# Nodes laid out partition by partition: one index order for all node tables of a two-layer graph network

### Which function is being tuned?

```python
h = relu(layernorm(x))
e = relu(concat([edge_attr, h[src], h[dst]]) @ We1 + be1)
e = relu(e @ We2 + be2) @ We3 + be3
agg = segment_sum(e, dst)
x = x + (relu(relu(concat([h, agg]) @ Wn1 + bn1) @ Wn2 + bn2) @ Wn3 + bn3)
h = relu(layernorm(x))
q = softmax(h[src] @ u - h[dst] @ u + c)
for m in range(8):
    y = y + segment_sum(q[:, m:m+1] * h[dst] * weight, src) @ w[m]
x = x + y + b
```

### Which lines change?

- The node order becomes n = 25 * partition + block, so each partition holds 25 consecutive nodes and each node array moves in 125 pieces.
- x is loaded ahead of the indices. The index cast moves into the first normalisation; the copies of the transposed indices are reordered, and those of the weights come after the flag that chooses the windowed path.
- Side A of all blocks is computed and copied ahead of side B, each in its own half of ab; the flag's transpose stands between them. The edge loads of the first four groups are issued ahead of B's store.
- The node features, logits and lists share one tile of full rows, and are stored in two transfers of whole rows instead of three of parts.
- sT and yT keep node order in their columns, so the matmuls and transposes that take one block read them with a step of 25 elements.
- The running degree sums are formed within each partition first and then across partitions.

```diff
-        hv = sb("hv", [P, NB, HV])
...
-        ab = sb("ab", [P, NB, 2 * D])
-        sm = sb("sm", [LANES, TG, NB, DC])
+        ab = sb("ab", [P, 2, NB, D])
+        smf = sb("sm", [LANES, NB * HW])
...
+        tab_a, tab_b = ab[:, 0], ab[:, 1]
+        abf = ab[:].rearrange("p h b f -> p (h b f)")
+        sq = tab_a
+        sT_of = sT[:].rearrange("c (p b) -> c b p", b=NB)
         yT = sT[0:D, :]
-        smf = sm[:].rearrange("p q b f -> p (q b f)")
+        yT_of = yT.rearrange("c (p b) -> c b p", b=NB)
...
+        rows = smf[:].rearrange("p (b f) -> p b f", b=NB)
+        lists = rows[:, :, HV:HW]
+        hv = rows[0:P, :, 0:HV]
...
-        nodes = "(b p) f -> p b f"
+        nodes = "(p b) f -> p b f"
...
+            sp.dma_start(x[:], a["x"].rearrange(nodes, p=P)).then_inc(x_in, 16)
             sp.dma_start(rawi[:, 0], a["src"].rearrange("(c q p) -> q c p", q=IC, p=P)).then_inc(idx_in, 16)
...
-            done_act(sp, ("ab", NCH - 1))
-            sp.dma_start(tA.rearrange(nodes, p=P), ab[:, :, 0:D]).then_inc(tA_out, 16)
+            done_act(sp, ("a", NOC - 1))
+            sp.dma_start(tA.rearrange(nodes, p=P), tab_a).then_inc(tA_out, 16)
...
+                for j in range(RB):
+                    edges0w(0, j)
                 sp.wait_ge(b_split, PARTS)
-                sp.dma_start(tB3.rearrange("(b p k) f -> p b (k f)", p=P, k=PARTS),
+                sp.dma_start(tB3.rearrange("(p b k) f -> p b (k f)", p=P, k=PARTS),
                              b_parts.rearrange("p b k f -> p b (k f)")).then_inc(b_out, 16)
...
-            sp.dma_start(tH[:, HV:HW].rearrange(nodes, p=P), lists[0:P]).then_inc(lists_out, 16)
             for half, chunks in HALVES:
                 b0, b1 = blocks_in(chunks)
                 done_dve(sp, ("u", half))
-                sp.dma_start(tH[b0 * P:b1 * P, 0:HV].rearrange(nodes, p=P), hv[:, b0:b1, :]).then_inc(hv_out, 16)
+                sp.dma_start(tH.rearrange(nodes, p=P)[:, b0:b1, :], rows[0:P, b0:b1, :]).then_inc(hv_out, 16)
             sp.wait_ge(u_split, 2 * PARTS - 1)
-            sp.dma_start(tU3.rearrange("(b p k) m -> p b (k m)", p=P, k=PARTS),
+            sp.dma_start(tU3.rearrange("(p b k) m -> p b (k m)", p=P, k=PARTS),
                          u_parts[:].rearrange("p b k m -> p b (k m)")).then_inc(u_out, 16)
...
-                sp.dma_start(out[b0 * P:b1 * P, :].rearrange(nodes, p=P), h[:, b0:b1, :]).then_inc(y_out, 16)
+                sp.dma_start(out.rearrange(nodes, p=P)[:, b0:b1, :], h[:, b0:b1, :]).then_inc(y_out, 16)
...
-            for c in range(NCH):
-                b = chunk_blocks(c)
-                done_pe(act, ("ab", c))
-                act.copy(ab[:, b[0]:b[-1] + 1, :], bank[c % 2][0:P, 0:len(b) * 2 * D].rearrange(
-                    "p (b f) -> p b f", f=2 * D)).then_inc(act_step, 1)
+            for n, (s, c) in enumerate(TABLES):
+                b0, b1 = out_blocks(c)
+                done_pe(act, (s, c))
+                act.copy((tab_a, tab_b)[s == "b"][:, b0:b1, :], bank[n % 2][0:P, 0:(b1 - b0) * D].rearrange(
+                    "p (b f) -> p b f", f=D)).then_inc(act_step, 1)
...
-                    act.copy(sT[:, lo:hi], bank[c % 2][0:DC, 0:hi - lo]).then_inc(sum_act, 1)
+                    act.copy(sT_of[:, b[0]:b[-1] + 1, :], bank[c % 2][0:DC, 0:hi - lo].rearrange(
+                        "c (b p) -> c b p", p=P)).then_inc(sum_act, 1)
...
+            def raw_floats():
+                dve.wait_ge(idx_in, 48)
+                step(dve.tensor_copy(raw[:, 0:2], rawi))
+                done_dve(dve, "rawf")
...
+            layer_norm("", 0, NB, h[:], raw_floats)
+
+            def turned(k):
                 what, half = k // 2, k % 2
                 lo, hi = (0, 6 * IC) if half == 0 else (6 * IC, NT)
                 done_pe(dve, ("turn", k))
-                t = (src_i, dst_i, wgt)[what]
-                tf = (src_f, dst_f, wgt)[what]
-                step(dve.tensor_copy(t[:, lo:hi], bank[2 + k][0:P, 0:hi - lo]))
-                if what == 2:
-                    done_dve(dve, ("turned", k))
-                step(dve.tensor_copy(tf[:, lo:hi], bank[2 + k][0:P, 0:hi - lo]))
+                step(dve.tensor_copy((src_i, dst_i, wgt)[what][:, lo:hi], bank[2 + k][0:P, 0:hi - lo]))
+                if what < 2:
+                    step(dve.tensor_copy((src_f, dst_f)[what][:, lo:hi], bank[2 + k][0:P, 0:hi - lo]))
+
+            for k in (2, 3, 0, 1):
+                turned(k)
...
+            for k in (4, 5):
+                turned(k)
...
-                of_b = ab[:, :, D:2 * D]
-                done_act(dve, ("ab", NCH - 1))
+                of_b = tab_b
+                done_act(dve, ("b", NOC - 1))
...
+            def node_table(n, s, c):
+                if n >= 2:
+                    done_act(pe, TABLES[n - 2])
+                b0, b1 = out_blocks(c)
+                for b in range(b0, b1):
+                    last = pe.matmul(bank[n % 2][0:P, (b - b0) * D:(b - b0 + 1) * D], hT[:, b * P:(b + 1) * P],
+                                     w_ab[:, 0:D] if s == "a" else w_ab[:, D:2 * D], start=True, stop=True)
                 last.then_inc(pe_step, 1)
 
-            pe.transpose(bank[5][0:D, 0:DC], w3[:], ident[0:DC, 0:DC]).then_inc(pe_step, 1)
-            done_act(pe, "w3T")
-            pe.matmul(bank[6][0:DC, 0:D], XT[0:D, 0, 0:DC], wn1a[:], start=True, stop=True).then_inc(pe_step, 1)
-
+            for n, (s, c) in enumerate(TABLES[0:NOC]):
+                node_table(n, s, c)
             pe.wait_ge(win_dve, WIN_SPAN[0])
             pe.transpose(bank[4][0:1, 0:P], span[:, 0:1], ident[0:P, 0:P]).then_inc(win_pe, 1)
 
+            for n, (s, c) in enumerate(TABLES[NOC:]):
+                node_table(NOC + n, s, c)
...
-                    last = pe.matmul(bank[7][0:P, b:b + 1], sT[:, b * P:(b + 1) * P], ident[0:DC, D:DC],
+                    last = pe.matmul(bank[7][0:P, b:b + 1], sT_of[:, b, :], ident[0:DC, D:DC],
...
-                    pe.matmul(bank[c % 2][0:D, 0:hi - lo], w3[:], sT[:, lo:hi], start=False, stop=True
+                    pe.matmul(bank[c % 2][0:D, 0:hi - lo], w3[:], sT_of[:, chunk_blocks(c)[0]:chunk_blocks(c)[-1] + 1, :],
+                              start=False, stop=True
...
-                        last = pe.transpose(bank[1 + c][0:P, (b - b0) * D:(b - b0 + 1) * D], yT[:, b * P:(b + 1) * P],
+                        last = pe.transpose(bank[1 + c][0:P, (b - b0) * D:(b - b0 + 1) * D], yT_of[:, b, :],
```

More of the change, by code:

```diff
@@ L128, in build_gnn @@
         deg_up = sb("deg_up", [P, 2, NB])
+        upto = sb("upto", [P, 3])
         start_i = sb("start_i", [LANES, NB], I32)
@@ L144, in build_gnn @@
         nT2 = sb("nT2", [DC, N])
-        ab = sb("ab", [P, NB, 2 * D])
-        sm = sb("sm", [LANES, TG, NB, DC])
+        ab = sb("ab", [P, 2, NB, D])
+        smf = sb("sm", [LANES, NB * HW])
         urow = sb("urow", [P, NB, M])
-        sq = ab[:, :, 0:D]
+        tab_a, tab_b = ab[:, 0], ab[:, 1]
+        abf = ab[:].rearrange("p h b f -> p (h b f)")
+        sq = tab_a
+        sT_of = sT[:].rearrange("c (p b) -> c b p", b=NB)
         yT = sT[0:D, :]
-        smf = sm[:].rearrange("p q b f -> p (q b f)")
+        yT_of = yT.rearrange("c (p b) -> c b p", b=NB)
+        sm = smf[:, 0:TG * NB * DC].rearrange("p (q b f) -> p q b f", q=TG, b=NB)
         raw = smf[0:IC, 0:3 * NIC * P].rearrange("p (k c e) -> p k c e", k=3, e=P)
-        rawi = ab[0:IC].rearrange("p b f -> p (b f)")[:, 0:2 * NIC * P].bitcast(I32).rearrange(
+        rawi = abf[0:IC, 0:2 * NIC * P].bitcast(I32).rearrange(
             "p (k c e) -> p k c e", k=2, e=P)
-        lists = smf[:, 0:NB * 2 * LL].rearrange("p (b f) -> p b f", b=NB)
+        rows = smf[:].rearrange("p (b f) -> p b f", b=NB)
+        lists = rows[:, :, HV:HW]
+        hv = rows[0:P, :, 0:HV]
         X = sb("X", [128, RB, TG, 2 * D])
@@ L193, in build_gnn @@
         Z = sb("Z", [P, 2, TG, ZC])
-        zrow = ab[:].rearrange("p b f -> p (b f)")[:, 0:2 * ZC].rearrange("p (j f) -> p j f", j=2)
+        zrow = abf[:, 0:2 * ZC].rearrange("p (j f) -> p j f", j=2)
         Zf = Z[:].rearrange("p j q f -> p (j q f)")
@@ L197, in build_gnn @@
         key_w = Zf[0:IC, 0:2 * NIC * P].rearrange("p (c e t) -> p c e t", e=P, t=2)
-        key_raw = hv[0:IC].rearrange("p b f -> p (b f)")[:, 0:NIC * P].rearrange("p (c e) -> p c e", e=P)
+        key_raw = found[0:IC].rearrange("p n t -> p (n t)")[:, 0:NIC * P].rearrange("p (c e) -> p c e", e=P)
         b_parts = G[0:P].rearrange("p j q f -> p (j q f)").bitcast(BF16)[:, 0:NB * PARTS * D].rearrange(
@@ L244, in build_gnn @@
         deg_pe, deg_dve, start_ready = sem("deg_pe"), sem("deg_dve"), sem("start_ready")
-        lists_in, lists_out = sem("lists_in"), sem("lists_out")
+        lists_in = sem("lists_in")
         yT_zero = sem("yT_zero")
@@ L295, in build_gnn @@
         LN = ("mean", "xc", "sq", "var", "rstd", "norm", "relu")
-        dv.add("rawf", *((n, "") for n in LN), "neg_u", "w_ex")
-        for k in range(6):
```

(111 more changed lines are left out.)

### Where does the old version spend its time?

One profiled execution on the slowest core, in us unless ns is written; L12 is line 12 of the kernel. 1 busy time (PEld: TensorE's weight loads), 2 busy tenths in 40 slices (PEclk: granted clock), 3 DMA queues, 4 the chain that ended last, 5 costly groups with the idle time before them and its releaser, 6 DMA issues.

```text
span 2379.8 us, 53485 instructions
## 1 busy us (share of the span) xinstructions
PE 1681.6 (71%) x9991; PEld 1176.9 (49%) x9991; DVE 1423.2 (60%) x6162; ACT 556.3 (23%) x1978; POOL 1625.9 (68%) x1700
## 2 busy tenths in 40 slices
PE   4698898988998898889845555555555555555654
PEld 3365555555555555556434444444444444444544
DVE  5344444444444444443358888888888888888885
ACT  2233333333333333332111111111111111111110
POOL 2677777777777777774446767676676766767673
PEclk7789999899989989998555555555555555555555
DMA  2544444444444444442243333333333333333332
GB/s 64 114 99 101 97 94 101 97 96 101 95 98 98 98 96 101 97 98 59 51 89 91 92 90 92 90 94 90 91 94 90 94 90 92 92 89 94 90 94 56
DMA packets 373832, 216.97 MB, mean 91 GB/s; under 512 B 303455, under 2 KB 347006, under 8 KB 373806
## 3 DMA queue, kind: packets, MB, share of 16 engines
q0 software_dynamic: 66800, 113.26, 21.3%
q1 hardware_dynamic: 305322, 102.18, 18.7%
q10 hardware_dynamic: 1684, 1.24, 0.2%
HBM read 209.80 MB, written 6.69 MB: 91 GB/s over the span
## 4 chain that ended last, share of the span: by engine, by line
DVE 30%; issue 25%; POOL 17%; PE 14%; DMA 6%; DVEq 6%; ACT 0%; POOLq 0%; SPq 0%; ACTq 0%
POOL X L563 17%; DVE EQW L1106 4%; DMA X<-table_src,slot_s 3%; DVE EQW L1112 3%; DVE OT L951 3%; PE bank L1328 3%; PE bank L1311 2%; DVE EX L1152 2%; DVEq L1171 2%; DVE r L1144 2%; DVE r L1148 2%; DVE r L1139 2%; PE bank L1337 2%; DVE OE L1157 2%; DVE sT L1173 2%
## 5 line engine op out<-in xcount | busy, mean ns | idle before, releaser
L571 POOL DMA_INDIRECT G<-table_node_and_list,slot_s x825 | 795.6, 964 | 379.7 <-issue 210.7
L563 POOL DMA_INDIRECT X<-table_src,slot_s x825 | 789.6, 957 | 301.3 <-issue 281.9
L1446 PE MATMUL bank<-Q,G 125*64 125x128 f32 x1650 | 415.1, 424 | 180.5 <-DVE Q L1165 180.4
L1446 PEld LDWEIGHTS bank<-Q,G 125*64 125x64 f32 x1650 | 313.8, 221 | 193.5 <-issue 125.0
L1311 PE MATMUL bank<-filler 128*128 128x384 bf16 x1100 | 375.1, 341 | 2.8 <-issue 2.8
L965 DVE TENSOR_TENSOR sT<-sT,bank 65x16 f32 x275 | 46.2, 168 | 548.3 <-PE bank L1347 518.2
L1457 PE MATMUL bank<-R,w_z 65*64 65x64 f32 x1104 | 133.8, 316 | 278.1 <-DVE sT L1173 278.1
L951 DVE TENSOR_SCALAR OT<-KBT,base_p 48x375 bf16<-48x375 int32 x550 | 233.4, 424 | 97.6 <-DMA KBT<-in_dst 42.4
L1457 PEld LDWEIGHTS bank<-R,w_z 65*64 65x64 f32 x1104 | 122.9, 224 | 282.3 <-issue 281.0
L1328 PE MATMUL bank<-XT,w_ex 128*64 128x375 f32 x550 | 250.6, 540 | 0.0
L1319 PE MATMUL bank<-ident,X 125*128 125x125 f32 x825 | 146.6, 289 | 135.0 <-DMA X<-table_src,slot_s 102.7
(11 more groups left out here) (168 smaller groups left out, 2051.1 us busy)
## 6 DMA issues: line engine op xcount, KB each, us to landing
KBT<-in_dst SPq DMA_DIRECT2D x550, 70.3 KB, 2.1
X<-in_edge_attr SPq DMA_DIRECT2D x275, 93.8 KB
HK<-keys SPq DMA_DIRECT2D x275, 93.8 KB
X<-table_src,slot_s POOLq DMA_INDIRECT x825
G<-table_node_and_list,slot_s POOLq DMA_INDIRECT x825
BW<-table_dst_parts SPq DMA_DIRECT2D x275, 6.0 KB
UW<-table_logit_src_parts SPq DMA_DIRECT2D x275, 0.8 KB
table_node_and_list<-sm SPq DMA_DIRECT2D x1, 1562.5 KB
```

The lines of the kernel that those rows point to most:

```text
L563: pool.indirect_dma_start(X[:, j, q, D:2 * D], None, tA, bass.IndirectOffsetOnAxis(ap=slot_s[:, j, q:q + 1], axis=0)).then_inc(gat_a[0][j] ...
L571: pool.indirect_dma_start(G[:, j, q, :], None, tH, bass.IndirectOffsetOnAxis(ap=slot_s[:, j, q:q + 1], axis=0)).then_inc(g_gather[j], 16)
L1446: last = pe.matmul(bank[2 + j % 2][0:D, 0:WM], G[0:P, j, q, 0:D], Q[:, j % 2, q].rearrange("p m n -> p (m n)"), start=(q == 0), stop=(q == ...
```

### What were the times without the change?

| | |
|---|---|
| time, median of 3 | 2379.07 us (2378.26 to 2379.49) |
| time of the profiled execution | 2381.61 us |
| its span | 2379.8 us |
| PE busy | 1681.6 us (71%) |
| GpSimd (POOL) busy | 1625.9 us (68%) |
| DVE busy | 1423.2 us (60%) |
| mean granted TensorE clock | 0.705 |
| DMA packets | 373832, of these 303455 under 512 B |

### What happened to the run time?

The kernel needs nearly the same time, 0.26% less.

The changed kernel takes 2374.19 us (median of 19 runs, 2370.2 to 2379.4) against 2380.01 us for the kernel before (19 runs, 2377.08 to 2383.73). The ratio is 0.9974, 95% interval 0.9968 to 0.998: faster by 0.26%, less than a quarter of the 26 us that were forecast. The profiled execution has a span of 2373.6 us, against 2379.8.

What follows compares the result with a forecast made beforehand. The prediction left the edge loops' cost per edge unchanged and took the serial stretches around them to be bound by transfers of many short pieces. Gains of 12 + 9 + 5 = 26 us gave 2353 us, range 2338 to 2367.

Steps and rivals of the forecast that it cites:

- about 190 GB/s and 2 us of latency: Rate and delay for long pieces in all node transfers, estimated from the index loads' 500-byte pieces (806 KB).
- Prologue: Stretch before the first edge loop: x and B's parts land sooner, gathers start earlier; 12 us gained.
- x was to land near 7 us: Before the first normalisation: x lands near 7 us instead of 17.6.
- The write of B's parts: Before the first loop: takes about 8 us, ending near 63.5 us instead of 76.9.
- the normalisation: Before the table matmuls: the index cast now stands inside it, so about 6 us of x's gain remain.
- The two passes of the tables: Before the first loop: the tables' matmuls go twice over hT, 10.55 us becoming an estimated 18.
- B's parts were ready: Before their write ahead of the first loop: ready near 55.5 us instead of 62.
- Middle: Between the loops: second-half rows and logits land about 7 us after 1197.5, second loop starts about 9 us earlier.
- End: From the last addition to the end of the span, 8.4 us before: about 5 us gained.
- the three stretches of the forecast: The serial stretches before, between and after the two edge loops: 12, 9 and 5 us gained.
- The rival named in the prediction: Strided sT and yT reads make TensorE matmuls three times as long: some 45 us added, 2398 us; slower given 0.04.

### Why was the prediction right and wrong?

The direction was right and the size was wrong: 26 us were forecast, 5.8 us were measured (2380.01 to 2374.19 us).

The main cause of the small gain is that the changed kernel's node transfers keep only 5 of the 16 DMA engines busy, since the arrays still lie on 125 partitions. This accounts for 14 of the 20 us that were missing. While the whole rows are stored in long pieces, the DMA share is 0.31 and the rate 133 GB/s. With each node transfer cut into 112 and 13 partitions, and nothing else changed, the share rose to 0.96, the rate to 317 GB/s, and the kernel took 2360.25 us, 14 us less than the changed kernel. With the cut into 124 partitions and 1 instead, the share fell to 0.25, the rate to 98 GB/s, and it took 2395.89 us. Length does count at the same 125 partitions: list words in 512-byte pieces went at 87 GB/s, whole rows in 800-byte pieces at 100, in long ones at 133. The Trainium skill, DMA: Bandwidth & Descriptors, section "Why a DMA increments its semaphore by 16 and not by 1", states the rule by which the number of engines is chosen: the largest number up to 16 that divides the slowest dimension of both sides. It makes 5 of 125 partitions, 16 of 112, 4 of 124 and 15 of 75; the shares of 0.31, 0.96 and 0.25 agree.

The step that failed first is the rate, and with it the number of engines that carry a transfer. It was taken from the index loads, "about 190 GB/s and 2 us of latency", which lie on 75 partitions and keep most of the engines busy (a share of 0.89 in the kernel before), and carried over to arrays on 125 partitions because their pieces were to be longer. Each term inherited it:

- Prologue, forecast 12 us. x was to land near 7 us; its first reduction came at 11.89, and at 7.17 with the cut at 112. The write of B's parts was to take about 8 us and took 14.3, against 6.3 with that cut. The indices queue behind x and landed at 16.3 us, so the normalisation ended 3.5 us earlier (its last step starts at 24.19 instead of 27.70), not 6. The two passes of the tables were sized about right: 18 us forecast, 20.0 measured. B's parts were ready at 61.2 us, not 55.5: the copies of B's half ended only at 51.9 us, and each of the three casts took 1.82 us instead of 1.03. What came through at the end of the first loop is 7.4 us.
- Middle, forecast 9 us. Counted from the last copy of logits, DVE's first comparison came 15.6 us later instead of 22.9, so 7.3 us sooner, but only 3.9 us of this came through. The failed step is that the gain was read from DVE's start, which had waited for the split logits. The loop also needs the gathered rows, and the gathers wait for the whole rows in memory: this wait stayed at 10.4 us after the last logits copy (10.4 before), since 128 list words per node had moved behind the logits, and the faster pieces just paid for them. Stored by themselves early, the lists left 8.6 us; with the cut at 112 it was 6.0. DVE then spent the rest of its early start waiting for rows: it was 10.8 us ahead of the kernel before at the first group and 7.4 at the seventh. Another 2.6 us went by the end of the loop, 2.0 of them in a wait for the rows of the last group (2.48 us instead of 0.49), and why they came late was not tested.
- Between the loops, 3.9 us were lost from the last addition into sT to the last copy of logits, where the forecast had none: 1.2 us in the degree matmuls with their stepped weights (10.59 to 11.76), and 2.2 us in the first logits matmuls (4.74 to 6.92), for which the granted clock was 0.72 of full speed in one stretch before and 0.50, the 1.2 GHz level, after. It is not the stepped reads: the same matmuls took 4.12 us at a granted clock of 0.84 with the cut at 124, which keeps them, and 6.92 us at 0.50 with the cut at 112. What lets the clock rise there was not tested.
- End, forecast 5 us. From the end of the last addition to the end of the span it was 8.4 us before and 6.4 after, so 2; with the cut at 112 it was 3.7 us. The transposes of yT with stepped reads gave 0.6 back (5.51 to 6.09), which leaves 1.4.

The span is thus shorter by 7.4 - 3.9 + 3.9 - 2.6 + 1.4 = 6.2 us. In the profiled execution with the cut at 112, the three stretches of the forecast gained 10.4, 7.8 and 4.1 us, nearer to its 12, 9 and 5, and 4.3 us were again lost between the loops. So most of what was missing in the three terms came from the rate, and the loss between the loops is a term that the forecast put at nothing.

The rival named in the prediction, stepped reads of sT and yT slowing TensorE threefold, did not come: those matmuls took 7 to 11% longer (a pair over 500 columns of sT 1.79 us instead of 1.67, the degree matmuls 11.76 instead of 10.59), not 200%.

The reordering by itself gained nothing. With the old node order under the new order of work the kernel took 2386.85 us, slower than before (ratio 1.0029, 1.0019 to 1.004). Putting A ahead of B let the gathers start 4.7 us sooner, but it delays B, and B's store in short pieces kept the first loop waiting for B's parts until 85.48 us (85.00 before), so the loop ended at 1117.24 us (1117.71 before). The whole rows, in 800-byte pieces, then held the second loop's gathers for 15.6 us after the last logits copy instead of 10.4.

### What carries over to other kernels?

Before crediting a transfer with a rate, look at the DMA share in its own stretch. With long pieces, a steady 0.31 or 0.25 was here the sign that few engines carried it, and then the partition count is the first thing to change and the length of the pieces the second. With short pieces the share is a poorer sign: on the same 125 partitions it read 0.35 for 800-byte pieces and 0.44 for 288-byte ones. Don't carry a rate from one transfer to another whose partition count differs. When an engine starts a loop earlier, compare its lead a few groups in with that of the engine that supplies it, before counting on the earlier start: here 10.8 us were 7.4 by the seventh group.

### What did the runs show of the hardware?

Cutting off 13 of 125 partitions into a transfer of their own more than doubled the rate (133 to 317 GB/s), and cutting off a single one lowered it to 98 GB/s.

A cast from f32 to bf16 of the same 125x1600 elements took longer after B's half had become contiguous. Grouped instructions of the kernel before (count, busy us, mean ns, idle before):

```profile
L991 DVE CAST G<-ab 125x1600 bf16<-125x1600 f32 x3 | 3.1, 1025 | 2.1 <-issue 2.0
```

and of the changed kernel:

```profile
L1016 DVE CAST G<-ab 125x1600 bf16<-125x1600 f32 x3 | 5.5, 1820 | 5.2 <-ACT ab L692 5.1
```

The output keeps its 25 runs of 64; only the source's layout and address changed. The Trainium skill, VectorE: DVE Perf Modes, section "What auto-detection actually checks", lets a single-source operation in SBUF use its mode of two results per cycle when the outermost dimensions of source and destination are both even or equal. Before, both have 25; a contiguous source carried as one run of 1600 would meet a destination of 25, which fits the loss, though no run here separates it from the new address. The node order is not the reason: the same cast took 1.82 us with the old one too, once B's half was contiguous.

Stepped reads of 25 elements cost TensorE little: the weights of the degree matmuls 11.76 us instead of 10.59 for 50 of them.
